# A one-layer transformer over image patches: tile 1's tokens inside the weight pieces, an earlier table load, a wide q/k product and two running sums per tile

**Profiler page.** The page is one execution under the profiler, slowest core; times in us unless marked ns, Lnnn a source line. Parts: engine busy times, 40 slices in busy tenths (PEclk is TensorE's granted clock), DMA queues, the critical chain, the costliest instruction groups (busy, mean ns, idle before and its releaser), DMA issues.

```text
span 66.2 us, 1275 instructions
## 1 busy us (share of the span) xinstructions
PE 60.9 (92%) x388; PEld 52.3 (79%) x388; DVE 48.8 (74%) x150; ACT 28.5 (43%) x97; POOL 26.6 (40%) x67
## 2 busy tenths in 40 slices
PE   5995689999999999999999999999999999999930
PEld 4644368999999999998678888888888887887920
DVE  0019495659999696897926899869969988899860
ACT  0382273097786789999560283271413101000000
POOL 4022009436646469919081658704572360000000
PEclk9999999999999999999999999999999999999997
DMA  0999999999700000000000000002000200102002
GB/s 0 265 405 355 367 398 394 299 410 404 280 0 0 10 0 0 10 0 0 10 0 0 0 0 0 0 1 70 0 5 4 67 10 15 64 0 79 0 0 79
DMA packets 3300, 6.62 MB, mean 100 GB/s; under 512 B 354, under 2 KB 1630, under 8 KB 3294
## 3 DMA queue, kind: packets, MB, share of 16 engines
q1 hardware_dynamic: 2745, 5.74, 24.3%
q10 hardware_dynamic: 549, 0.80, 3.5%
HBM read 5.92 MB, written 0.63 MB: 99 GB/s over the span
## 4 chain that ended last, share of the span: by engine, by line
PE 80%; DMA 9%; DVE 5%; ACTq 1%; issue 1%; DVEq 0%
PE bank L621 14%; PE bank L623 13%; PE bank L622 13%; DMA rows<-rows_in 9%; PE bank L691 7%; PE bank L703 4%; PE bank L644 4%; DVE acc L602 4%; PE bank L732 3%; PE bank L657 3%; PE bank L655 3%; PE bank L658 3%; PE bank L727 2%; PE bank L713 2%; PE bank L680 2%; PE bank L739 2%
## 5 line engine op out<-in xcount | busy, mean ns | idle before, releaser
L602 DVE SCALAR_TENSOR_TENSOR acc<-bank,weights,acc 128x256 f32<-128x256 f32 (+1 forms) x40 | 19.1, 482 | 1.6
L621 PE MATMUL bank<-ew_hi,xn_hi 128*128 128x512 f32 (+5 forms) x52 | 18.9, 364 | 0.0
L623 PE MATMUL bank<-ew_hi,xn_lo 128*128 128x512 f32 (+5 forms) x52 | 17.8, 343 | 0.0
L622 PE MATMUL bank<-ew_lo,xn_hi 128*128 128x512 f32 (+5 forms) x52 | 17.8, 343 | 0.0
L621 PEld LDWEIGHTS bank<-ew_hi,xn_hi 128*128 128x128 f32 (+1 forms) x52 | 9.6, 184 | 1.5
L623 PEld LDWEIGHTS bank<-ew_hi,xn_lo 128*128 128x128 f32 (+1 forms) x52 | 9.6, 184 | 1.4
L622 PEld LDWEIGHTS bank<-ew_lo,xn_hi 128*128 128x128 f32 (+1 forms) x52 | 9.6, 184 | 1.0
L375 POOL TENSOR_SCALAR var_eps<-moments 128x1 f32<-128x1 f32 (+1 forms) x10 | 2.8, 276 | 12.3 <-DVE moments L495 12.1
L370 POOL TENSOR_TENSOR ew_lo<-ew_raw,ew_hi 128x256 fp32r<-128x256 f32 (+1 forms) x7 | 5.9, 862 | 1.1 <-ACT ew_hi L408 0.6
L377 POOL TENSOR_TENSOR rstd<-var_eps,minus_half 128x1 f32<-128x1 f32 (+1 forms) x10 | 5.8, 582 | 0.8
L489 DVE TENSOR_TENSOR wl_lo<-wl_raw,wl_hi 128x512 fp32r<-128x512 f32 (+1 forms) x3 | 2.2, 743 | 4.8 <-ACT wl_hi L408 4.7
(11 more groups left out here) (94 smaller groups left out, 123.2 us busy)
## 6 DMA issues: line engine op xcount, KB each, us to landing
ew_raw<-expert_w SPq DMA_DIRECT2D x3, 512.0 KB, 10.0
x_raw<-x_t SPq DMA_DIRECT2D x3, 384.0 KB, 7.5
wqkv_raw<-wqkv_in SPq DMA_DIRECT2D x1, 384.0 KB, 7.1
out<-acc SPq DMA_DIRECT2D x3, 128.0 KB
wl_raw<-w_and_x ACTq DMA_DIRECT2D x1, 376.0 KB, 5.0
wl_raw<-w_and_x SPq DMA_DIRECT2D x1, 376.0 KB, 4.5
x_raw<-x_t SPq DMA_DIRECT2D x1, 342.0 KB, 5.9
late<-late_in SPq DMA_DIRECT2D x1, 317.0 KB, 7.8
```

What stands on the lines that cost most here:

```text
L602: nc.vector.scalar_tensor_tensor(out=acc[0:n, t, :], in0=bank_of("y", i)[0:n, first + j * D:first + (j + 1) * D], scalar=weights[0:n, t, e ...
L621: nc.tensor.matmul(out_ap, stat_hi, mov_hi, start=start, stop=False)
L622: nc.tensor.matmul(out_ap, stat_hi, mov_lo, start=False, stop=False)
L623: return nc.tensor.matmul(out_ap, stat_lo, mov_hi, start=False, stop=stop)
```

**Starting point.**

- median of 3 runs: 68.33 us (68.07 to 68.51)
- the profiled execution: 68.24 us, its span 66.2 us
- granted TensorE clock: 0.994
- PE busy: 60.9 us (92%)
- PEld busy: 52.3 us (79%)
- DVE busy: 48.8 us (74%)
- ACT busy: 28.5 us (43%)
- POOL busy: 26.6 us (40%)
- chain that ended last: PE 80%, DMA 9%, DVE 5%

**Reference program.**

```python
h = einsum('bnf,df->bnd', patches, W_lin) + b_lin          # F = 768, D = 256
h = concat([class_token, h]) + position_embeddings
h = concat([cls_tok, h])                                   # (16, 38, 256)
n = layernorm(h)
Q, K, V = n @ Wq.T + bq, n @ Wk.T + bk, n @ Wv.T + bv      # 256 -> 128
attn = softmax(causal(Q @ K.T) * 128 ** -0.5)
h = h + (attn @ V) @ Wo.T + bo
n = layernorm(h)
gate = softmax(n @ gate_w + gate_b)                        # 8 experts
w = gate * (gate >= 0.1); w = w / where(sum(w) == 0, 1, sum(w))
h = h + sum over e of w[:, e] * (n @ expert_w[e] + expert_b[e])
```

**Patch.** Several parts change together. (1) The tokens of tile 1 are laid beside tile 0's in the four pieces of the embedding weight (wl), so its own load is gone and the matmuls of both tiles go piece by piece. (2) ACT's queue issues the load of the table rows ahead of its two wl pieces. (3) q and k of tiles 1 and 2, and of tiles 3 and 4, are computed in one product of 256 columns, from split operands with three fp32r matmuls; tile 0 stays as it was. The splits of the normalised tokens and of the two weights are new work on ACT and DVE. (4) The second norm leaves out its factor rstd: it makes mean - h, and the factor -rstd goes into the gate logits and the expert weights ("scaled"). (5) Each tile has two running sums, one that starts from h2 and takes experts 0, 2, 4, and one that starts from a copy of the bias product, made by ACT, and takes 1, 3, 5; they are merged before experts 6 and 7. (6) The lists of all engines and the use of the banks are ordered anew, and some splits change engine. The reordered lists of PE, DVE, ACT and POOL are left out of the diff, as are new buffers and semaphores.

```diff
-WL_WIDE = D + 120
+WL_WIDE = D + RAW_TILES * OWN + 4
 HALF = FC // 2
+
+
+QK_GROUPS = ((0,), (1, 2), (3, 4))
+QK_GROUP_OF = {t: g for g, tiles in enumerate(QK_GROUPS) for t in tiles}
...
-        "load_wl.0 load_wl.2 load_x.1 load_x.2 load_wqkv.0 load_x.3 load_late.0 load_x.4 load_onehot.0 "
-        "load_eb.0 load_ew.0 load_ew.1 load_ew.2 load_ew.3 load_ew.4"),
+        "load_wl.0 load_wl.2 load_x.2 load_wqkv.0 load_x.3 load_late.0 load_x.4 load_onehot.0 load_eb.0 "
+        "load_ew.0 load_ew.1 load_ew.2 load_ew.3 load_ew.4"),
     "tensor": (
...
-        "load_wl.1 load_wl.3 load_rows.0 load_turn.0 "
+        "load_rows.0 load_wl.1 load_wl.3 load_turn.0 wl_hi.2 onehot.0 wl_hi.3 bv.0 x_hi.0 x_hi.1 wqk_hi.0 "
...
+            for part in (xn1_hi, xn1_lo):
+                nc.gpsimd.memset(part[:, :, 1, OWN:P].bitcast(F32), 0.0).then_inc(gaps_cleared, 1)
...
-                        nc.gpsimd.tensor_scalar(shift[0:n, i:i + 1], moments[0:n, 1, i, 0:1], rstd[0:n, 1, i, :],
-                                                -1.0, ALU.mult, ALU.mult).then_inc(shift_ready, 1)
+                        nc.gpsimd.tensor_scalar(minus_rstd[0:n, i:i + 1], rstd[0:n, 1, i, :], -1.0, None,
+                                                ALU.mult).then_inc(minus_rstd_ready, 1)
                 elif stage == "weights":
                     n = SLOTS_OF[i]
                     c = gate_cols[0:n, i, :]
                     pool.wait_ge(picked_ready, i + 1)
                     then(nc.gpsimd.tensor_scalar(c[:, 4:5], c[:, 3:4], SUM_GUARD, None, ALU.max))
                     then(nc.gpsimd.tensor_tensor(c[:, 5:6], c[:, 4:5], minus_one[0:n, :], ALU.pow))
+                    pool.wait_ge(minus_rstd_ready, i + 1)
+                    nc.gpsimd.tensor_scalar(scaled[0:n, i, :], picked[0:n, i, :], c[:, 5:6], minus_rstd[0:n, i:i + 1],
+                                            ALU.mult, ALU.mult).then_inc(scaled_ready, 1)
...
+                elif stage == "xn1_hi":
+                    n = SLOTS_OF[i]
+                    act.wait_ge(xn1_turned, i + 1)
+                    nc.scalar.copy(xn1_hi[:, :, i, 0:n],
+                                   bank_of("turn1", i)[:, 0:D].rearrange("p (c n) -> p c n", c=DC)[:, :, 0:n]
+                                   ).then_inc(xn1_hi_ready, 1)
+                elif stage == "wqk_hi":
+                    act.wait_ge(wqkv_loaded, 16)
+                    nc.scalar.copy(wqk_hi[:], wqkv[:, :, 0:2, :]).then_inc(wqk_hi_ready, 1)
                 elif stage == "copy_qk":
-                    n = SLOTS_OF[i]
+                    tiles = QK_GROUPS[i]
+                    t, wide = tiles[0], len(tiles) * P
                     act.wait_ge(qk_done, i + 1)
                     for m, to in enumerate((q_t, k_t)):
-                        nc.scalar.activation(to[:, i, 0:n], bank_of("qk", i)[:, m * P:m * P + n], ACT.Identity,
+                        src = bank_of("qk", i)[:, m * wide:(m + 1) * wide].rearrange("p (t n) -> p t n", n=P)
+                        n = P if len(tiles) > 1 else SLOTS_OF[t]
+                        nc.scalar.activation(to[:, t:t + len(tiles), 0:n], src[:, :, 0:n], ACT.Identity,
                                              bias=biases[:, m:m + 1]).then_inc(qk_ready, 1)
...
-                    act.wait_ge(shift_ready, i + 1)
-                    nc.scalar.activation(xn2[0:n, i, :], h2[0:n, i, :], ACT.Identity, bias=shift[0:n, i:i + 1],
-                                         scale=rstd[0:n, 1, i, :]).then_inc(xn2_ready, 1)
+
+                    act.wait_ge(var_ready[1], i + 1)
+                    nc.scalar.activation(xn2[0:n, i, :], h2[0:n, i, :], ACT.Identity, bias=moments[0:n, 1, i, 0:1],
+                                         scale=-1.0).then_inc(xn2_ready, 1)
...
+                elif stage == "start_acc":
+                    n = SLOTS_OF[i]
+                    act.wait_ge(biased, i + 1)
+                    nc.scalar.copy(acc[0:n, 1, i, :], bank_of("bias", i)[0:n, 0:D]).then_inc(acc_ready, 1)
...
+                elif stage == "xn1_lo":
+                    n = SLOTS_OF[i]
+                    dve.wait_ge(xn1_t_ready, i + 1)
+                    dve.wait_ge(xn1_hi_ready, i)
+                    low(xn1_lo[:, :, i, 0:n], xn1_t[:, :, i, 0:n], xn1_hi[:, :, i, 0:n]).then_inc(xn1_lo_ready, 1)
+                elif stage == "wqk_lo":
+                    dve.wait_ge(wqk_hi_ready, 1)
+                    low(wqk_lo[:], wqkv[:, :, 0:2, :], wqk_hi[:]).then_inc(wqk_lo_ready, 1)
...
+                    dve.wait_ge(minus_rstd_ready, i + 1)
+                    nc.vector.tensor_scalar(raw_logits[0:n, i, :], bank_of("y", FIRST_Y[i])[0:n, 0:EXPERTS],
...
-                elif stage == "start_acc":
-                    n = SLOTS_OF[i]
-                    dve.wait_ge(biased, i + 1)
-                    nc.vector.tensor_tensor(acc[0:n, i, :], bank_of("bias", i)[0:n, 0:D], h2[0:n, i, :],
-                                            ALU.add).then_inc(acc_ready, 1)
+                elif stage == "merge":
+
+                    n = SLOTS_OF[i]
+                    dve.wait_ge(y_added, EXPERTS * i + 6)
+                    nc.vector.tensor_tensor(acc[0:n, 0, i, :], acc[0:n, 0, i, :], acc[0:n, 1, i, :],
+                                            ALU.add).then_inc(merged, 1)
                 elif stage == "add_y":
-                    t, es = Y_OF[i]
+
+                    t, e = divmod(i, EXPERTS)
                     n = SLOTS_OF[t]
-                    first = EXPERTS if es[0] == 0 else 0
-                    if first:
+                    y, (_, es) = next((y, use) for y, use in enumerate(Y_OF) if use[0] == t and e in use[1])
+                    at = es.index(e) * D + (EXPERTS if es[0] == 0 else 0)
+                    chain = e % 2 if e < 6 else 0
+                    before = acc[0:n, chain, t, :]
+                    if e == 0:
                         dve.wait_ge(gated_done, t + 1)
-                        dve.wait_ge(weights_ready, t + 1)
-                        dve.wait_ge(acc_ready, t + 1)
+                        dve.wait_ge(scaled_ready, t + 1)
+                        dve.wait_ge(h2_ready, t + 1)
+                        before = h2[0:n, t, :]
                     else:
-                        dve.wait_ge(y_done, i - t)
-                    for j, e in enumerate(es):
-                        if e > 0:
-                            dve.wait_ge(y_added, EXPERTS * t + e)
-                        nc.vector.scalar_tensor_tensor(
-                            out=acc[0:n, t, :], in0=bank_of("y", i)[0:n, first + j * D:first + (j + 1) * D],
-                            scalar=weights[0:n, t, e:e + 1], in1=acc[0:n, t, :], op0=ALU.mult,
-                            op1=ALU.add).then_inc(y_added, 1)
+                        dve.wait_ge(y_done, y - t)
+                        if e == 1:
+                            dve.wait_ge(acc_ready, t + 1)
+                        elif e == 6:
+                            dve.wait_ge(merged, t + 1)
+                        else:
+                            dve.wait_ge(y_added, i if e == 7 else i - 1)
+                    nc.vector.scalar_tensor_tensor(
+                        out=acc[0:n, chain, t, :], in0=bank_of("y", y)[0:n, at:at + D], scalar=scaled[0:n, t, e:e + 1],
+                        in1=before, op0=ALU.mult, op1=ALU.add).then_inc(y_added, 1)
...
-                elif stage == "embed_raw":
-
-                    t, cut = divmod(i, len(WL_CUTS))
-                    b = take_bank("embed", t) if cut == 0 else bank_of("embed", t)
-                    pe.wait_ge(x_in[1] if t else wl_in[cut], 16)
-                    c0, chunks = (0, FC) if t else WL_CUTS[cut]
-                    xs = x_tile(x_raw, 1) if t else wl_raw[:, :, D:D + OWN]
+                elif stage in ("embed_raw0", "embed_raw1"):
+
+                    t = int(stage[-1])
+                    b = take_bank("embed", t) if i == 0 else bank_of("embed", t)
+                    pe.wait_ge(wl_in[i], 16)
+                    c0, chunks = WL_CUTS[i]
                     for c in range(c0, c0 + chunks):
-                        nc.tensor.matmul(b[0:OWN, 0:D], xs[:, c, :], wl_raw[:, c, 0:D], start=c == 0, stop=False)
+                        nc.tensor.matmul(b[0:OWN, 0:D], wl_raw[:, c, D + t * OWN:D + (t + 1) * OWN],
+                                         wl_raw[:, c, 0:D], start=c == 0, stop=False)
...
+                    tiles = QK_GROUPS[i]
+                    t, wide = tiles[0], len(tiles) * P
+                    if len(tiles) == 1:
+                        n = SLOTS_OF[t]
                         pe.wait_ge(wqkv_loaded, 16)
-                    pe.wait_ge(xn1_t_ready, i + 1)
+                        pe.wait_ge(xn1_t_ready, t + 1)
+                    else:
+                        pe.wait_ge(wqk_lo_ready, 1)
+                        pe.wait_ge(gaps_cleared, 2)
+                        pe.wait_ge(xn1_lo_ready, tiles[-1])
                     b = take_bank("qk", i)
```

(71 more changed lines are left out.)

**After the run.** New time over old: 1.0128, so slower.

The changed kernel takes 69.12 us (68.95 to 69.35) against 68.27 us before; the ratio is 1.0128, with a 95% interval of 1.0097 to 1.0158. It is slower by 0.85 us, where 2.2 us less was forecast. The profiled execution took 69.03 us, its span 67.2 us. All ratios here leave out executions that took over 1.5% more than the fastest of the same kernel.

A forecast was written before the change was run, and what follows sets the result against it. TensorE was taken to bound the kernel, running gapless after the table wait. 68.3 - 1.7 (start) - 0.7 (q and k) - 0.2 (sums and norm) + 0.4 (new gaps) = 66.1 us, between 65.0 and 67.6.

The forecast's parts named there:

- I put the end of both tiles near 8.0 us: Start of TensorE's list: plain matmuls of tiles 0 and 1, run as weight pieces land, end near 8.0 us.
- gain of 1.7 us: Largest term, the start: tile 1's 2.75 us of plain matmuls move earlier; split matmuls start near 9.3 instead of 11.22 us.
- 0.7 for q and k: Second term: two tiles take 1.76 us, a pair's four split triples 1.4 us; two pairs save 0.7 us.
- 0.2 for the sums and the norm: The two sums matter little to the end, the shorter second norm hides behind matmuls; both together save 0.2 us.
- 0.4 for gaps: Charge of 0.4 us for new gaps, against about 3 us more each on VectorE and ScalarE, much in attention.
- The named way to a slower kernel: Late attention chain of tiles 1 to 4, expert splits queued behind casts: TensorE stands 4 us, 69.7 us; slower given 0.06.
- The next work, tile 2's split tokens, is set by its load: After the plain matmuls: first half cast from 8.71 to 9.22 us, so TensorE can start it near 9.3 us.

**Why the prediction was wrong.**

**Main cause.** The table rows, now ahead on ACT's queue, and the weight pieces, now carrying tile 1, together brought the last weight piece at 9.3 us instead of 6.2 us, and 12 records of plain matmuls (each fp32 matmul leaves two in the trace; 2.6 us, 0.216 us apart) follow it. So the first split matmul started at 12.04 instead of 11.22 us, and this 0.82 us is nearly all of the 0.93 us by which TensorE ended later. Putting the queue's order back in the changed kernel, and nothing else, moved the piece to 7.1 us, the split matmuls to 10.71 us, and the kernel from 69.12 to 68.15 us, level with before (0.9979 of it, 0.9957 to 1.0001). Of the piece's 3.1 us delay, 2.2 us are thus the queue's order and 0.9 us the larger pieces. With the same swap of loads made alone in the kernel before, the time rose by 0.66% (0.23 to 1.10%).

**The step that failed: "I put the end of both tiles near 8.0 us".** The forecast was 66.1 us. It had the tile 1 work of 2.75 us move into gaps ahead of the table wait, for a gain of 1.7 us. It said that the last piece would land later, but gave it no time and charged nothing for the load put in front of it. Nor does 8.0 us leave room for the work behind that piece: a chunk (one of six slices of the product) of one tile is two records, 0.43 us; two tiles and two chunks make 1.7 us, and in the list a further 0.86 us of tile 1 stands behind the wait. Had the piece landed at 6.2 us as before, the end would still have been at 8.8 us or later. By 9.3 us + 2.6 us + the table's matmul the start comes out at 12.0 us, which is what was seen. The end that the forecast put at 8.0 us was at 12.0 us, and the gain of 1.7 us was a loss of 0.8 us. This term alone makes 2.5 of the 3.0 us between forecast and result. For the rest of the kernel the forecast saved 0.5 us (0.7 for q and k, 0.2 for the sums and the norm, less 0.4 for gaps), and TensorE took 52.3 us against 52.2 us there. The named way to a slower kernel, a stand of 4 us between 15 and 35 us, is not what happened: the one wait there was under half a microsecond.

**A second step that failed: "The next work, tile 2's split tokens, is set by its load".** The forecast let TensorE start that work near 9.3 us, since the cast of its first half had ended at 9.22 us in the kernel before. In the changed list ACT makes that cast behind the cast of the last weight piece and behind a wait for another load, and it ended only near 11.35 us. So even with all plain matmuls done by 8.0 us the split matmuls could not have started before that. With the queue's order back the cast ended near 10.66 us and the split matmuls started at 10.71 us: there the start came right behind the cast, and the last piece had been there for 3.6 us.

The Trainium skill, "DMA: Bandwidth & Descriptors", section "Queues, rings and completion order", says that each DMA engine consumes the descriptors of a queue in ring order and takes turns between the queues that have work. The trace agrees with the first half: the second piece landed at 4.4 us when it was ahead of the table on its queue and at 7.1 us behind it. No run tests the second half. The table load has 156 KB. It made the second piece land 2.7 us later and the fourth 2.2 us; 0.6 us of the latter is the later issue (1.8 instead of 1.2 us). In its first 4 us the changed kernel's DMA moved 122 GB/s, and 168 GB/s with the order back. Why it moved less was not taken apart.

**The table was not the wait to remove.** Loaded first, it was there by 6.69 us, but DVE's list had two casts and two low parts of the weights before it, which began only when the delayed second piece came at 7.14 us; DVE took the table at 9.05 us, and TensorE reached its matmul at 11.05 us. The 0.92 us wait of the kernel before was real, but what fills it costs more: with the rows first in the kernel before, the waits for pieces were 1.37 and 0.30 us instead of one of 0.72 us, and the embedding of tile 0 closed 0.28 us later.

**Without the swap the move of tile 1 was no gain in the kernel before.** In the kernel before, tile 0 is embedded first, and tile 1's 2.6 us of matmuls run while DVE and POOL normalise tile 0. Interleaved, tile 0 is done later: its table matmul went from 8.60 to 9.94 us with tile 1 in the pieces and enough warm-up, TensorE then waited for tile 0's norm until 13.08 us, and the kernel took 0.49% more (0.27 to 0.71%). It had started its split matmuls 0.39 us earlier than the kernel before, and was 0.35 us behind it right after that wait, at 13.38 instead of 13.03 us. A forecast that looks only at the start of the next matmul does not see this.

**A lower clock at the start: true, but not the cause here.** In the changed kernel TensorE stood for 1.1 us between warm-up and first piece, and then ran its plain matmuls 0.43 us apart until about 8.2 us, half the rate of 0.216 us, which is 1.2 instead of 2.4 GHz. With ten more warm-up matmuls the rate was full at once, and the kernel still took 68.9 us (1.0118 of before, against 1.0128), because it then waited for the pieces. Where the pieces were not late it did count: with tile 1 in the pieces of the kernel before, six more warm-up matmuls brought the split matmuls from 11.38 to 10.83 us.

**q and k: the size was right, and it was given back.** The forecast gave 0.7 us and charged 0.4 us for new gaps. TensorE saves about 0.6 us, and waits 0.45 us before the second pair for the low parts of the tokens, which DVE had not finished. With the same pairs in plain fp32, without any split, the kernel took 69.14 us against 69.12 us: no gain of the split is seen here.

**The two sums and the shorter norm: 0.2 us expected, none seen.** From TensorE's last end to the end of the last addition it was 0.68 us before and is 0.80 us now. The end of the changed kernel on DVE:

```profile
62.23 1.27 DVE L660 SCALAR_TENSOR_TENSOR acc<-bank,scaled,acc 128x256 f32<-128x256 f32 x3 [0.41 <-PE bank L682]
63.53 0.43 DVE L637 TENSOR_TENSOR acc<-acc 128x256 f32<-128x256 f32 x1
64.07 1.07 DVE L660 SCALAR_TENSOR_TENSOR acc<-bank,scaled,acc 128x256 f32<-128x256 f32 x2
```

The merge stands in the last chain, and experts 6 and 7 still follow each other. These two parts were not tried alone.

**What to carry to other kernels.**

When a product runs piece by piece behind its loads, price the start as the landing of the last piece plus all work that the list puts behind it, and check each other input of the next step in the list of the engine that makes it; how much work was moved forward says nothing until these times are known. A small load put first on a queue delayed both pieces behind it here, by 2.2 and 2.7 us, so find out first whether its reader could use it earlier: here DVE's own list held it back by 2.4 us. And filling idle time with the next tile's work can delay the tile whose vector work was being hidden.

**What the runs showed of the hardware.**

- A short stand after the warm-up went with a long stretch at TensorE's lower rate. In the kernel before the first plain matmul came 0.1 us after the warm-up's last, and full rate was there from the second record on. With 0.35 us of idle time in front of it (the changed kernel with its queue's order back) the plain matmuls ran at half rate until 5.6 us, with 0.7 us (tile 1 in the pieces) until 8.0 us, with 1.1 us (changed kernel) until 8.2 us. The length of the stretch does not follow the gap: with 0.64 us (q and k in plain fp32) it lasted until 8.7 us, and with 0.31 us (table rows first in the kernel before) the records were at full rate from the second on. More warm-up removed it in both kernels where it was tried; these runs made the gap shorter and the warm-up longer at once, and which of the two counts was not separated. The profile's granted clock reads 1.00 all through this stretch in the changed kernel; the trace holds no change of the clock before the one to full at 8.28 us, and only the 0.43 us between records shows the lower level.
- Once full, the rate stayed through waits of 0.7 and 1.0 us for pieces (19 and 24 warm-up matmuls) and of 1.37 us (table rows first in the kernel before).
- DVE's two low parts of the tokens of tiles 3 and 4 took 1.62 us together, from 24.75 us, while POOL was at work on expert weights; the one of tile 2 took 0.41 us at 19.80 us. The wait before the second q/k pair ends with them. That POOL's work is the reason was not tried.
